# An extra block of 60 products on a blank tile, five scale instructions moved one stage earlier, and a reordered tile table

### What is the reference?

```python
x = _L0_conv_ref(x, ...)      # per image: softmax(q k^T over 256 positions) @ v, 192 channels; x + Wo y + bo
t = _to_tokens(x)
t = t + _L1_attn_ref(_ln_t(t), ...)   # per image: softmax(q k^T / 4) @ v @ Wd + bd
t = t + _L1_ffn_ref(_ln_t(t), ...)
...
def _L1_ffn_ref(hidden_states, Wr, br, Wfc, bfc, Wproj, bproj):
    logits = x @ Wr + br
    probs = jax.nn.softmax(logits, axis=-1)
    topk_w, topk_i = jax.lax.top_k(probs, 2)
    topk_w = topk_w / jnp.sum(topk_w, axis=-1, keepdims=True)
    for e in range(8):
        w = jnp.sum(jnp.where(topk_i == e, topk_w, 0.0), axis=-1)
        he = jax.nn.gelu(x @ Wfc[e] + bfc[e], approximate=True) @ Wproj[e] + bproj[e]
        out = out + w[:, None] * he
```

### What was edited?

TensorE gets a second `warm_up(60)` directly behind the last ranks, ahead of the wait for `tab_b`; the first block stays behind that wait. The four instructions that work out the experts' scales and the `memset` of `packed` move from the table's stretch into the step in which image 7 alone has its second attention layer. In the table, the first rows (`gj`, `b_j`, `tab_b`) now come ahead of the experts (`e_j`, `tab_e`, `tab_w`).

```diff
+            def ffn_scales():
+                v.tensor_scalar(wx_all[:, :], wmg[:, :, 0].bitcast(I32), EXPONENT, None, ALU.bitwise_xor).then_inc(S["xra_ok"], 1)
+                v.tensor_scalar(inv_fc[:, :], wmg[:, :, 0], 2.0 ** (ROOT_EXP - W_EXP - H_EXP), None, ALU.mult).then_inc(S["ffn_scales"], 1)
+                v.scalar_tensor_tensor(inv_pr[:, :], wmg[:, :, 0], 2.0 ** (...), wmg[:, :, 1], ALU.mult, ALU.mult).then_inc(S["ffn_scales"], 1)
+                dve.wait_ge(S["xra_ok"], 1)
+                v.tensor_scalar(g_sc[:, :], wx_all[:, :].bitcast(F32), 2.0 ** (W_EXP - FC_EXP - ROOT_EXP), None, ALU.mult).then_inc(S["ffn_scales"], 1)
+                v.memset(packed[:, :, :], 0.0).then_inc(S["pk_ok"], 1)
...
                     last.then_inc(S["att_norm"], 1)
+                if l1 is not None and l0 is None:
+                    ffn_scales()
                 if rt is not None:
                     rows_hi(rt, range(1, T) if l1 is not None else range(T))
...
-            v.tensor_reduce(e_j[:, :], ge_j[:, :, :], AX, ALU.add).then_inc(S["ej_ok"], 1)
             v.tensor_tensor(gj[:, :, :], ge_j[:, :, :], jmp..., ALU.mult).then_inc(S["gj_ok"], 1)
             dve.wait_ge(S["gj_ok"], 1)
             v.tensor_reduce(b_j[:, :], gj[:, :, :], AX, ALU.add).then_inc(S["bj_ok"], 1)
+            dve.wait_ge(S["bj_ok"], 1)
+            v.tensor_tensor(tab_b[:, :], b_j[0:1, :], base_j[0:1, :], ALU.add).then_inc(S["tab_ok"], 1)
+            v.tensor_reduce(e_j[:, :], ge_j[:, :, :], AX, ALU.add).then_inc(S["ej_ok"], 1)
             dve.wait_ge(S["ej_ok"], 1)
             v.tensor_scalar(tab_e[:, :], e_j[0:1, :], float(E - 1), None, ALU.min)
...
-            dve.wait_ge(S["bj_ok"], 1)
-            v.tensor_tensor(tab_b[:, :], b_j[0:1, :], base_j[0:1, :], ALU.add).then_inc(S["tab_ok"], 1)
-            (the four scale instructions and the memset of packed, now in ffn_scales)
...
             images(pe, step, prepare, ready)
+            warm_up(WARM_C)
             pe.wait_ge(S["tab_ok"], 1)
             warm_up(WARM_C)
```

More of the change, by code:

```diff
@@ L820, in queries @@
                 v.tensor_scalar(qk_sb[:, 1, :], B_QK[1][:, 0:2 * C], L0_SCALE, None, ALU.mult).then_inc(S["qk_ev_d"], 1)
+            def ffn_scales():
+                v.tensor_scalar(wx_all[:, :], wmg[:, :, 0].bitcast(I32), EXPONENT, None, ALU.bitwise_xor).then_inc(S["xra_ok"], 1)
+                v.tensor_scalar(inv_fc[:, :], wmg[:, :, 0], 2.0 ** (ROOT_EXP - W_EXP - H_EXP), None, ALU.mult).then_inc(S["ffn_scales"], 1)
+                v.scalar_tensor_tensor(inv_pr[:, :], wmg[:, :, 0], 2.0 ** (FC_EXP - 1 - 2 * W_EXP + 2 * ROOT_EXP), wmg[:, :, 1], ALU.mult, ALU.mult).then_inc(S["ffn_scales"], 1)
+                dve.wait_ge(S["xra_ok"], 1)
+                v.tensor_scalar(g_sc[:, :], wx_all[:, :].bitcast(F32), 2.0 ** (W_EXP - FC_EXP - ROOT_EXP), None, ALU.mult).then_inc(S["ffn_scales"], 1)
+                v.memset(packed[:, :, :], 0.0).then_inc(S["pk_ok"], 1)
             def step(l0, l1, rt, prepare=None):
```

### Where does the old version spend its time?

How to read it: one execution, slowest core, us unless ns; L and a number is a source line. 1 busy time by engine, 2 the same in 40 slices (tenths; PEclk the granted TensorE clock), 3 DMA queues, 4 the chain that set the end, 5 groups by cost and what they waited for, 6 DMA issues and landing times.

```text
span 337.9 us, 9847 instructions
## 1 busy us (share of the span) xinstructions
PE 292.7 (87%) x3009; PEld 260.5 (77%) x3010; DVE 239.2 (71%) x746; ACT 215.6 (64%) x473; POOL 138.9 (41%) x135
## 2 busy tenths in 40 slices
PE   8989999999989999988227998899989999989940
PEld 6768887877869686876116897899979999989930
DVE  2247888888797878887582568588867888868740
ACT  2377686868677685855202786677767777768620
POOL 4000140635444452717450034545464655554451
PEclk9999999999999999999857999999999999999995
DMA  6982718182635534111143122434343343343331
GB/s 185 348 253 105 245 37 256 37 249 68 228 98 149 178 119 161 35 35 37 47 139 88 26 36 40 71 48 59 58 59 47 59 58 59 50 71 52 44 35 12
DMA packets 25131, 33.62 MB, mean 99 GB/s; under 512 B 3088, under 2 KB 22324, under 8 KB 24084
## 3 DMA queue, kind: packets, MB, share of 16 engines
q1 hardware_dynamic: 17380, 25.93, 25.1%
q0 software_dynamic: 7152, 7.02, 13.8%
q10 hardware_dynamic: 576, 0.40, 0.4%
HBM read 23.16 MB, written 10.17 MB: 99 GB/s over the span
## 4 chain that ended last, share of the span: by engine, by line
PE 39%; DMA 18%; DVE 18%; issue 10%; ACT 5%; POOL 5%; POOLq 1%; DVEq 1%; ACTq 0%; SPq 0%
DMA out<-o_sb,early 13%; PE ps L1251 8%; PE ps L1038 6%; PE ps L1039 5%; PE ps L1261 5%; DMA early<-xrows 3%; PE ps L1183 3%; POOL h_sb L496 2%; DVE st L712 2%; PE ps L1203 2%; PE ps L1204 2%; POOL rstd L489 1%; PE ps L1109 1%; DVE h_sb L906 1%; DMA xrows<-pay,dst 1%
## 5 line engine op out<-in xcount | busy, mean ns | idle before, releaser
L538 POOL DMA_INDIRECT out<-o_sb,early x39 | 70.9, 1819 | 82.9 <-DVE o_sb L1013 60.8
L1251 PE MATMUL ps<-xt_sb,raw 128*128 128x128 f16 x1170 | 73.1, 221 | 0.2 <-ACT xt_sb L548 0.2
L1019 DVE SCALAR_TENSOR_TENSOR raw<-raw,g_sc 128x512 f16<-128x512 f32 x78 | 44.7, 615 | 37.7 <-ACT raw L696 37.5
L1251 PEld LDWEIGHTS ps<-xt_sb,raw 128*128 128x128 f16 x1170 | 68.0, 99 | 0.6 <-ACT xt_sb L548 0.5
L1261 PE MATMUL ps<-w_hi,raw 128*128 x468 | 62.0, 246 | 1.7 <-DVE raw L1019 1.7
L691 ACT ACTIVATE raw<-ps,inv_fc 128x512 f32<-128x512 f32 x78 | 41.1, 577 | 29.8 <-PE ps L1251 29.7
L1261 PE MATMUL ps<-w_lo,raw 128*128 x234 | 57.6, 246 | 0.0
L696 ACT ACTIVATE raw<-raw,g_sc 128x512 f16<-128x512 f32 x78 | 43.5, 611 | 0.0
L1261 PEld LDWEIGHTS ps<-w_hi,raw 128*128 128x128 f16 x468 | 38.5, 98 | 4.2 <-issue 2.0
L516 POOL DMA_INDIRECT xrows<-pay,dst x32 | 32.5, 1015 | 14.8 <-issue 12.6
L572 ACT ACTIVATE w_hi<-raw,w_sc 128x768 f32 (+3 forms) x32 | 31.9, 1007 | 7.2 <-DVE w_sc L763 7.2
(11 more groups left out here) (195 smaller groups left out, 566.6 us busy)
## 6 DMA issues: line engine op xcount, KB each, us to landing
raw<-w_ffn SPq DMA_DIRECT2D x8, 1344.0 KB, 7.0
early<-xrows SPq DMA_DIRECT2D x39, 97.0 KB, 1.9
raw<-w_ffn SPq DMA_DIRECT2D x8, 384.0 KB, 4.5
xcm<-x_cm SPq DMA_DIRECT2D x8, 192.0 KB, 4.3
xtm<-x_tm SPq DMA_DIRECT2D x8, 192.0 KB, 4.3
out<-t SPq DMA_DIRECT2D x8, 192.0 KB, 2.0
xrows<-padb SPq DMA_DIRECT2D x11, 97.0 KB, 10.0
bpr_s<-b_pr SPq DMA_DIRECT2D x1, 768.0 KB, 5.9
```

What stands on the lines that cost most here:

```text
L538: g.indirect_dma_start(out, bass.IndirectOffsetOnAxis(xg[:, t.u, COL_DST:COL_DST + 1].bitcast(I32), 0), o_sb[:, t.u, :], None, compute_op= ...
L1019: v.scalar_tensor_tensor(g_lo[:, fc.g, a:b, :], g_sb[:, fc.g, a:b, :], g_sc[:, bass.ds(e_fc, 1)], g_hi[:, fc.g, a:b, :], ALU.mult, ALU.sub ...
L1251: last = mm(bank(B_FC[fc.g][h], P, b - a, P)[:, f - a, :], w[:, fc.g, at + f * P:at + (f + 1) * P], xt_sb[:, fc.g, x, :], start=i == 0, st ...
```

### What were the times without the change?

| | |
|---|---|
| three runs | 338.85, 344.87, 337.73 us |
| the profiled execution: its own time | 339.71 us |
| its span in the profile | 337.9 us |
| TensorE busy | 292.7 us, 87% |
| VectorE busy | 239.2 us, 71% |
| ScalarE busy | 215.6 us, 64% |
| GpSimd busy | 138.9 us, 41% |
| mean granted TensorE clock | 0.964 of full speed |
| `warm_up` (L1051), all calls | 160 products, 13.7 us |

### Faster or slower?

The edit cost 1.4% of the run time.

| | changed kernel | kernel before | ratio, 95% interval |
|---|---|---|---|
| median of six executions each | 345.50 us (342.65 to 347.95) | 341.31 us (337.73 to 344.87) | 1.0139 [1.0085, 1.0192] |
| profiled execution | 342.65 us, span 340.8 | 339.71 us, span 337.9 | |

Executions more than about 1.5% above the fastest of the same kernel are left out of every ratio here, while the medians and the limits beside them contain all, so the two need not agree: in the repeat further down this takes ten of 23 executions from the kernel before and none of 12 from the changed one.

What follows compares the result with a forecast made beforehand. Ahead of the first tile, the chain through the last image's four indirect row writes was taken to set the time. Table 0, scales 0 and clock about +0.2 us on 338.85 gave 338.9 us, range 337.0 to 341.2.

Steps and rivals of the forecast that it cites:

- the base: Whole kernel before the change: 338.85 us, the time to which the forecast added its terms.
- The term of the clock: First tile's transposes: clock falls before or during them, 0 to 0.3 us lost, about +0.2 us in the sum.
- The table: Between last ranks and first tile: `tab_b` comes an estimated 0.7 us earlier, all of it into slack, 0 us.
- The scales: Last attention step: five moved instructions cost some 0.5 us of VectorE, swallowed by a 0.91 us wait, 0 us.
- The clock's course: Last ranks to first tile: clock up between 174 and 177 us, blocks done near 180, 3 to 4 us idle, clock falls.
- the bad case: First tiles: longer pause loses a clock the old block carried; products at half speed, scatters up to 2 us later, 341 us.

Runs made afterwards that it cites:

- blank products until the rows: On the changed kernel, 120 blank products in place of 60 behind the wait for the table: 342.51 us against 341.34, ratio 0.9983.
- padding rows late: On the changed kernel, the eight writes of padding rows moved behind the last expert's load: 343.24 us against 342.30, ratio 1.0043.

### Why was the prediction wrong?

The change was forecast at +0.2 us on 338.85, for 338.9 us with a range of 337.0 to 341.2. Measured were 345.5 us and a ratio of 1.0139 [1.0085, 1.0192]. Of the 6.65 us from the base to the measured time, 2.46 are the base itself (341.31 in place of 338.85), and 4.19 are the difference of the two medians, of which the forecast had 0.2.

**The main cause of the measured outcome**, as far as a trace shows it, is not the changed instructions: it is a later start of the execution, ahead of everything that was changed. In the profiled pair 2.65 of the 2.9 us between the spans (337.9 and 340.8) are there when the output product of image 0 runs (35.32 and 37.97 us), nearly 120 us before the first changed instruction. In that trace ScalarE waited 1.94 us for the second expert's weights and TensorE's clock fell to a mean of 0.57 from 28 to 32 us; the kernel before had neither. In seven of the eight traces of this study, whose programs have the same instructions up to there but for the padding writes in one, that product came anywhere from 34.81 to 37.97 us, and at 38.93 in one more; the changed kernel itself had it at 37.97 in one trace and at 34.90 in another. The changed kernel timed again, unedited, gave 342.39 us against 342.30, a ratio of 1.0070 [1.0034, 1.0105]. The extra block alone gave 1.0024 [0.9988, 1.0059], the moved scales and the reordered table alone 0.9997 [0.9956, 1.0038], and 60 products added where nothing waits for them 0.9976 [0.9934, 1.0017]. So neither a part of the change nor the whole of it, timed again, reproduces the 1.4%.

That late starts also made up the rest of the first comparison is an inference. The changed kernel's profiled execution (342.65 us) was the fastest of its six, so the 2.85 us from there to the median of 345.50 stand in no trace. What is on record is the mean granted clock of each execution: 0.950 to 0.960 in those six, 0.957 to 0.965 in the twelve of the repeat. In the kernel before the time goes with it: of 58 executions the nine under 339.3 us read 0.963 to 0.970, and the four over 345 us 0.934 to 0.944. In the changed kernel's twelve, which lie within 3.4 us, no such order shows. So its first six ran at a lower mean clock than the same program did later; where in the execution is known only for the profiled one.

**The step that failed: the base and its range.** The forecast stood on 338.85 us, the median of three executions, with a range of some 2 us to either side. The same kernel's median was 341.31 us over 6 executions, 341.34 over 35 and 342.30 over 23, and its single executions ran from 337.54 to 348.04 us. The base was 2.5 to 3.5 us low, and the range was narrower than the kernel's own spread. The three times already said so: one of them was 344.87. I read the middle of the three as if the other two were noise around it. With it the forecast put at nothing, without a reason, what single executions differ by ahead of the change: 4.1 us between the eight traces at the output product of image 0.

**The term of the clock: 0.2 us forecast, not resolved.** From the last ranks to the first tile's scatter the kernel before took 24.20 us, the changed one 25.03 and, in a second trace, 24.47; with the extra block alone it was 24.52. But the kernel with the 60 products at its end, which has the old code in this stage, took 24.70, and the one with the scales and the table alone, which has no extra block, took 25.13, the most of all. So no cost of the block stands out from a spread of 0.9 us. As to the times, the repeat's medians differ by 0.1 us while its ratio says 0.7% (2.4 us) with an interval from 0.3 to 1.05%. With every execution counted the changed kernel's mean in the repeat is 0.2% above the kernel before's, and the mean of every variant lies 0.2 to 0.4% above that of the kernel before in its own series, the one with its products at the end included. Against this stands that none of the changed kernel's 18 executions took less than 341.09 us, and 28 of the 64 of the kernel before did. Whether the change costs nothing or two microseconds is open, and no stage of the traces shows two.

**The table: as forecast.** The first rows' table was said to come about 0.7 us earlier and to gain nothing. It came 3.98 us after the last ranks in place of 4.78. The first load started when the last row write had landed (179.66 + 4.43 = 184.09, load at 184.32), 6.4 us after the table was written at 177.92.

**The scales: as forecast.** Five instructions moved ahead of the rows of image 6 were to be swallowed by a wait of 0.91 us. That wait is now 0.30 us, and the cast behind it comes 5.52 us after the step's first product, against 5.60 before.

**The clock's course: as forecast; the bad case did not arise in a trace.** The blocks were to be over 3 to 4 us ahead of the rows, and the clock to be low while the first tile is worked on. The pauses in the changed kernel's two traces were 3.38 and 4.39 us, and the clock was 0.50 from 186 to 192 us in the first of them. The Trainium skill, in "TensorE: Matmul & The Clock Gate", under "What's actually happening", says that the throttled state is the default and that activity releases it. The trace agrees: 30 products of 128 columns took 3.40 us behind the pause, and 1.68 us where blank products had run until the rows came. The bad case held that where the old block had carried the clock through the first tile, its loss delays the scatters by up to 2 us. In neither of the two traces with the old code did the block carry the clock: the first 30 products took 3.17 and 3.23 us there, and 3.38 and 3.11 in the changed kernel (lengths of the timeline, in which 3.40 and 1.68 us read 3.38 and 1.84). With the clock held at 1.00 the first scatter came 11.43 us after the first rows, 0.9 and 0.4 us sooner than in the changed kernel's two traces (12.35 and 11.84), although TensorE waited 1.29 us for the next tile's rows, which are turned ahead of the first tile's products. How much more it would be without that wait is not shown.

### What carries over to other kernels?

Before a change of half a per cent is forecast or believed, look at how far single executions of the kernel lie apart, and cut each trace at a point that the change can't reach: what differs ahead of that point in a pair of traces needn't be the change's, and a second trace of the same program shows whether it is. Ask also which of a kernel's executions the one trace is: here it was the fastest of six. Blank products kept the clock only where they lasted until the work arrived; here that brought the first scatter forward by 0.4 to 0.9 us and the time by nothing that can be seen. The table on VectorE was off the path from the start: the last write of routed rows ended five to six microseconds after it. That write would be the thing to shorten, which no run here tried.

### What did the runs show of the hardware that was not expected?

- The first products of the program, the same in all kernels, followed each other at 0.65 us from 7 us on in five traces, and at about 1.28 us in the other three (the extra block alone, blank products until the rows, padding rows late), where they reached the shorter time only near 10 us. The granted clock in the windows from 4 to 12 us reads 1.00 in all of them, so at the start of a trace the products' spacing, which differs by a factor of two as the two clock levels do, tells the clock better than the row. The Trainium skill, in "TensorE: Matmul & The Clock Gate", under "Seeing it yourself", warns that the recorded clock events can't be fully trusted and asks for a cross-check; these traces agree.
- The second expert's weights, the same 1.7 MB in the same order, kept ScalarE waiting for 0.55, 0.66, 1.66 and 1.94 us in four of the seven traces that have the padding writes beside them, and not at all in the other three. In the one trace without the padding writes (0.78 MB) there was no wait. Where the first products were slow (two of the three, and the one without the padding writes) ScalarE itself came to these weights only at 24.1 to 24.5 us, later than the 22.3 to 23.8 us at which they let it go on in the other four, so a late landing would not have shown there.
- The last indirect write of 128 rows took from 3.91 to 4.54 us to land in the eight traces: 3.91 to 4.24 in the three with the old table, 4.31 to 4.54 in the five with the reordered one. The time from the last ranks to the first rows does not follow it (12.36 to 12.80 us in the three, 12.54 to 12.77 in the five).
